# Second layer's top-1 experts run only on their own tokens, through rows scattered in device memory

### What is the reference?

```python
x = L0_attn_ids                                        # (8, 512, 128)
xn = layernorm(x)
s = l0_attn(xn)                                        # linear causal attention
x = x + s * silu(l0_moe(xn))                           # 8 experts, top 2, and a shared one
xn = layernorm(x)
s = l1_attn(xn)                                        # 16 heads, softmax of q and k over 8 channels
                                                       # (the context is summed over all tokens of a row of 512)
h = relu(xn @ W1 + b1);  sel = argmax(softmax(h @ W2 + b2))
y = 0
for e in range(8):
    mask = (sel == e)[..., None]
    y = y + ((xn * mask) @ expert_W[e] + expert_b[e]) * mask
x = x + s * silu(y)
```

### Which lines change?

`l_expert`, `l_prod`, `l_sum` and ScalarE's gate on their sum go. Chunks form three groups, (0,1,2), (3,4,5), (6,7). For each chunk TensorE counts ranks within an expert (`l_rank`), VectorE makes row numbers (`l_pos`), and GpSimd scatters the normalised rows with four indirect DMAs into an internal array `xb` sorted by expert (`l_send`). After the last chunk of a group VectorE makes a table of blocks of 128 rows (`l_table`); SyncE reads it into registers, pads each expert's last block (`pads`) and loads the blocks, four to a quad (`quads_in`). There are 5, 5 and 4 quads, whatever the routing. A quad is transposed, copied, multiplied with the expert's matrix in plain fp32 with addresses from registers, gated, and scattered to token order by four indirect DMAs (`q_tr`, `q_copy`, `q_mm`, `q_silu`, `q_return`). SyncE loads a chunk's gates back (`gates_in`) once all quads of its group have returned; `l_sg` and `l_fin` multiply and add as before. The copies and splits of the expert weights go, some tiles share memory, and the loop is written out.

```diff
+GROUPS = ((0, 1, 2), (3, 4, 5), (6, 7))
+QUADS = tuple((len(b) * NT + E + 2) // 4 for b in GROUPS)
+NQ = sum(QUADS)
+NB = 4 * max(QUADS)
+RW = 132
+CAP = max(len(b) for b in GROUPS) * T + P
+PADS = E * P
+DUMMY = E * P
+XROWS = E * CAP + DUMMY
+TRASH = B * T
...
+        xb = [nc.dram_tensor(f"xb{g}", (XROWS, RW), F32, kind="Internal").ap() for g in range(len(GROUPS))]
+        gtok = nc.dram_tensor("gtok", (GROWS, C), F32, kind="Internal").ap()
...
+        def schedule(head, iteration, tail):
             head()
-            iteration(1)
-            with eng.Fori(2, B - 1) as i:
+            for i in range(1, B - 1):
                 iteration(i)
             tail()
...
+            def pads(g):
+
+                sp.wait_ge(s_end_row, g + 1)
+                _, ends = nc.values_load_multi_w_load_instructions(
+                    end_row[g][0:1, :], engines=(mybir.EngineType.SP,), min_val=0, max_val=E * CAP - P,
+                    skip_runtime_bounds_check_because="counts of tokens")
+                for e in range(E):
+                    at = (g * 2 * E + e) * P
+                    sp.dma_start(xb[g][bass.ds(ends[e], P), :], pad_rows[at:at + P, :]).then_inc(s_pads[g], 16)
+
+            def quads_in(g):
+                sp.wait_ge(s_table, g + 1)
+                n = 4 * QUADS[g]
+                _, at = nc.values_load_multi_w_load_instructions(
+                    x_row[g][0:1, 0:n], engines=(mybir.EngineType.SP,), min_val=0, max_val=XROWS - P,
+                    skip_runtime_bounds_check_because="rows of blocks")
+                if g:
+
+                    for i in range(2):
+                        sp.wait_ge(s_ret[i], returned(i, first_quad(g)))
+                sp.wait_ge(s_dummy_in, 16 * len(GROUPS))
+                sp.wait_ge(s_pads[g], 16 * E)
+                sp.wait_ge(s_scat[g], 16 * NT * len(GROUPS[g]))
+                for j in range(QUADS[g]):
+                    for b in range(4):
+                        sp.dma_start(xq[j][:, b, :], xb[g][bass.ds(at[4 * j + b], P), :]).then_inc(s_xq[j], 16)
+
+            def gates_in(c):
+
+                g = group_of(c)
+                for i in range(2):
+                    sp.wait_ge(s_ret[i], returned(i, first_quad(g + 1)))
+                if c >= 3:
+                    sp.wait_ge(s_sg, c - 2)
+                sp.dma_start(gx[c % 3].rearrange("p (t d) -> p t d", d=C),
+                             gtok[c * T:(c + 1) * T].rearrange("(t p) d -> p t d", p=P)).then_inc(s_gx[c % 3], 16)
+
+            for g in range(len(GROUPS)):
+                at = (g * 2 + 1) * E * P
+                sp.dma_start(xb[g][E * CAP:E * CAP + DUMMY, :], pad_rows[at:at + DUMMY, :]).then_inc(s_dummy_in, 16)
+            pads(0)
+            quads_in(0)
+            gates_in(0)
+            gates_in(1)
+            gates_in(2)
+            pads(1)
+            quads_in(1)
+            store(0)
+            store(1)
+            store(2)
+            gates_in(3)
+            gates_in(4)
+            gates_in(5)
+            pads(2)
+            quads_in(2)
+            store(3)
+            store(4)
+            store(5)
+            gates_in(6)
+            gates_in(7)
+            store(6)
+            store(7)
...
+            def l_rank(c):
+
+                pe.wait_ge(s_mask, c + 1)
+                pe.wait_ge(s_qk_sub, c * NT + NT)
+                pe.wait_ge(s_ones_full, 1)
+                mm(L1[:, R_AT:R_AT + NT * E], tri_r[:, :], mask[:, :, :].rearrange("p t e -> p (t e)"), stop=False)
+                for t in range(NT):
+                    n = NT - t
+                    m = mask[:, t, :].rearrange("p (o e) -> p o e", o=1).broadcast_to([P, n, E])
+                    last = mm(L1[:, R_AT + (t + 1) * E:R_AT + (NT + 1) * E].rearrange("p (j e) -> p j e", e=E),
+                              full_r[:, :], m, start=False, stop=(t == NT - 1))
+                last.then_inc(s_rank, 1)
+
+            e_at = {}
+
+            def q_tr(j):
+                g = group_of_quad(j)
+                i = j - first_quad(g)
+                pe.wait_ge(s_xq[i], filled(i, g))
+                pe.wait_ge(s_silu, EX * min(B, 5 + g + (j >= 2)))
+                if positive(j):
+                    pe.wait_ge(s_xqT, j)
+                transpose_tiles(lambda t: UP[0][:, t * P:(t + 1) * P], lambda t: xq[i][:, t, 0:C], P, P).then_inc(s_q_tr, 1)
+
+            def q_mm(j):
+                g = group_of_quad(j)
+                i = j - first_quad(g)
+                if i == 0:
+
+                    pe.wait_ge(s_table, g + 1)
+                    _, e_at[g] = nc.values_load_multi_w_load_instructions(
+                        e_col[g][0:1, 0:4 * QUADS[g]], engines=(mybir.EngineType.PE,), min_val=0, max_val=(E - 1) * C,
+                        skip_runtime_bounds_check_because="columns of experts")
+                pe.wait_ge(s_xqT, j + 1)
+                if positive(j):
+                    pe.wait_ge(s_gq, j)
+                for b in range(4):
+                    at = e_at[g][4 * i + b]
+                    o = UP[1][:, b * C:(b + 1) * C]
+                    mm(o, ones_s[:, :], row_s[:, bass.ds(at + R_EXP, C)], stop=False)
+                    last = mm(o, xqT[j % 2][:, b * P:(b + 1) * P], wex[:, bass.ds(at, C)], start=False)
+                last.then_inc(s_q_mm, 1)
...
-                l_expert(i - 1, 4)
+                if i in (4, 5):
+                    q_mm(2 * (i - 4))
+                    q_tr(2 * (i - 4) + 1)
                 m_pT(i)
                 l_qT(i - 1)
                 l_ctx(i - 1)
                 a_sT(i + 1)
-                l_expert(i - 1, 5)
+                if i in (4, 5):
+                    q_mm(2 * (i - 4) + 1)
+                if i == 5:
+                    q_tr(4)
                 l_nd(i - 1)
                 a_comb(i + 1)
-                l_expert(i - 1, 6)
-                l_expert(i - 1, 7)
+                if i == 5:
+                    q_mm(4)
                 l_attT(i - 1)
                 l_proj(i - 1)
                 l_xT(i)
...
-                l_expert(B - 2, 2)
                 m_down(B - 1, 6)
+                l_rank(B - 2)
                 m_down(B - 1, 7)
-                l_expert(B - 2, 3)
+                q_tr(5)
                 m_down(B - 1, 8)
-                l_expert(B - 2, 4)
-                l_expert(B - 2, 5)
+                q_mm(5)
+                q_tr(6)
                 l_qT(B - 2)
                 l_ctx(B - 2)
                 m_pT(B - 1)
+                q_mm(6)
+                q_tr(7)
                 l_nd(B - 2)
-                l_expert(B - 2, 6)
-                l_expert(B - 2, 7)
+                q_mm(7)
+                q_tr(8)
                 l_attT(B - 2)
                 l_xT(B - 1)
                 l_proj(B - 2)
+                q_mm(8)
+                q_tr(9)
                 l_hid(B - 1)
                 l_qkv(B - 1, 0)
                 l_logits(B - 1)
-                l_expert(B - 1, 0)
+                q_mm(9)
                 l_qkv(B - 1, 1)
                 l_qkv(B - 1, 2)
-                l_expert(B - 1, 1)
                 l_qkv(B - 1, 3)
-                l_expert(B - 1, 2)
-                l_expert(B - 1, 3)
-                l_expert(B - 1, 4)
-                l_expert(B - 1, 5)
-                l_expert(B - 1, 6)
+                l_rank(B - 1)
                 l_qT(B - 1)
                 l_ctx(B - 1)
-                l_expert(B - 1, 7)
                 l_nd(B - 1)
                 l_attT(B - 1)
                 l_proj(B - 1)
+                for j in range(first_quad(2), NQ):
+                    q_tr(j)
+                    q_mm(j)
...
+            def q_copy(j):
+                act.wait_ge(s_q_tr, j + 1)
+                if positive(j - 1):
+                    act.wait_ge(s_q_mm, j - 1)
+                identity(xqT[j % 2][:, :], UP[0][:, :]).then_inc(s_xqT, 1)
+
+            def q_silu(j):
+                act.wait_ge(s_q_mm, j + 1)
+                if returned(j % 2, j):
+                    act.wait_ge(s_ret[j % 2], returned(j % 2, j))
+                slot = j % 2
+                nc.scalar.activation(gq[slot], UP[1][:, :], ACT.Silu).then_inc(s_gq, 1)
...
+                q_copy(5)
                 m_gate(B - 1)
+                q_silu(5)
+                q_copy(6)
                 l_qT(B - 2)
+                q_silu(6)
+                q_copy(7)
+                q_silu(7)
+                q_copy(8)
                 l_attT(B - 2)
                 l_xh(B - 1)
-                l_gate(B - 2)
+                l_s1(B - 2)
+                q_silu(8)
+                q_copy(9)
                 l_relu(B - 1)
                 l_v(B - 1, 0)
+                q_silu(9)
                 l_v(B - 1, 1)
                 l_exp(B - 1, 0)
                 l_v(B - 1, 2)
...
                 l_exp(B - 1, 3)
                 l_qT(B - 1)
                 l_attT(B - 1)
-                l_gate(B - 1)
+                l_s1(B - 1)
+                for j in range(first_quad(2), NQ):
+                    q_copy(j)
```

(229 more changed lines are left out.)

213 lines of the change are left out of this document (95 added, 118 removed).

### Where does the old version spend its time?

The page is one execution under the profiler, slowest core; times in us unless marked ns, Lnnn a source line. Parts: engine busy times, 40 slices in busy tenths (PEclk is TensorE's granted clock), DMA queues, the critical chain, the costliest instruction groups (busy, mean ns, idle before and its releaser), DMA issues.

```text
span 385.6 us, 6338 instructions
## 1 busy us (share of the span) xinstructions
PE 323.9 (84%) x1658; PEld 255.9 (66%) x1658; DVE 293.2 (76%) x810; ACT 197.2 (51%) x347; POOL 236.1 (61%) x287
## 2 busy tenths in 40 slices
PE   1788659998799969998789968998799969995962
PEld 0556447877678857877678847877678848873741
DVE  2756967699679977799579986799679984896682
ACT  2696426942576326942566426942576427811402
POOL 6247523598448855498348865498347865693192
PEclk9999869999899978999899989999899999998996
DMA  7800000000000000000000000000000000000010
GB/s 233 245 1 0 2 2 0 3 0 2 27 1 3 2 2 27 0 0 0 27 0 0 0 0 27 0 0 0 27 0 0 0 0 27 0 2 0 1 29 27
DMA packets 7270, 6.89 MB, mean 18 GB/s; under 512 B 812, under 2 KB 5828, under 8 KB 7254
## 3 DMA queue, kind: packets, MB, share of 16 engines
q1 hardware_dynamic: 7254, 6.70, 5.8%
HBM read 4.60 MB, written 2.10 MB: 17 GB/s over the span
## 4 chain that ended last, share of the span: by engine, by line
PE 38%; POOL 23%; DVE 14%; issue 12%; ACT 2%; POOLq 1%; DVEq 1%; ACTq 0%
PE bank L301 34%; POOL sum L1502 8%; DVE xn L974 7%; POOL sum L1507 5%; PE bank L311 4%; POOL rs L1447 3%; POOL sel L1512 2%; POOL act_l L1494 2%; DVE prod L1206 1%; DVE st L961 1%; ACT act_s L738 1%; DVE qk L1137 1%; DVE qk_sum L1128 1%; POOL ve L1443 1%; DVE mv L966 1%
## 5 line engine op out<-in xcount | busy, mean ns | idle before, releaser
L1494 POOL TENSOR_TENSOR act_l<-act_c,act_h 128x512 fp32r<-128x512 f32 x64 | 83.8, 1321 | 51.6 <-ACT act_h L685 51.5
L738 ACT ACTIVATE act_s<-bank,vec 128x512 f32<-128x512 f32 x72 | 49.4, 687 | 28.2 <-PE bank L301 25.4
L1074 DVE TENSOR_TENSOR act_c<-act_s,bank 128x512 f32<-128x512 f32 x64 | 43.8, 684 | 26.1 <-PE bank L301 11.8
L1502 POOL TENSOR_TENSOR sum<-prod 128x512 f32<-128x512 f32 x32 | 43.2, 1351 | 17.1 <-DVE prod L1206 17.1
L974 DVE TENSOR_SCALAR xn<-xs,mv,rs 128x128 f32 (+1 forms) x64 | 43.8, 745 | 7.4 <-POOL rs L1447 7.4
L685 ACT ACTIVATE act_h<-act_c 128x512 fp32r<-128x512 f32 x64 | 39.2, 623 | 17.9 <-PE bank L301 14.2
L301 PE MATMUL bank<-row_s,ones_s 128*128 128x512 f32 (+1 forms) x104 | 42.0, 403 | 5.9 <-ACT attT L685 4.8
L1206 DVE TENSOR_TENSOR prod<-bank,mask 128x512 f32<-128x512 f32 x64 | 42.7, 676 | 0.0
L301 PE MATMUL bank<-xh,wup_h 128*128 128x512 f32 x72 | 34.3, 477 | 0.5 <-ACT act_s L738 0.2
L301 PE MATMUL bank<-act_h,wdn_h 128*128 128x512 f32 x72 | 29.8, 414 | 3.3 <-POOL act_l L1494 3.3
L311 PE MATMUL bank<-cst,xn 128*128 128x128 f32 x64 | 12.8, 332 | 23.2 <-DVE xn L974 23.2
(11 more groups left out here) (166 smaller groups left out, 810.6 us busy)
## 6 DMA issues: line engine op xcount, KB each, us to landing
out<-xs SPq DMA_DIRECT2D x8, 256.0 KB, 2.3
wup<-w_up SPq DMA_DIRECT2D x1, 576.0 KB, 3.9
wdn<-w_dn SPq DMA_DIRECT2D x1, 576.0 KB
wex<-w_ex SPq DMA_DIRECT2D x1, 512.0 KB
cst<-consts SPq DMA_DIRECT2D x1, 281.5 KB, 3.0
xs<-x SPq DMA_DIRECT2D x1, 256.0 KB, 2.8
wqkv<-w_qkv SPq DMA_DIRECT2D x1, 192.0 KB
wpj<-w_pj SPq DMA_DIRECT2D x1, 64.0 KB, 3.3
```

Of the source, the lines that this page charges most:

```text
L738: nc.scalar.activation(act_s[k][:, :], UP[k % 2][:, :], ACT.Silu, bias=vec[:, V_UP + e:V_UP + e + 1]).then_inc(s_silu, 1)
L1074: v.tensor_tensor(act_c[k % NC][:, :], act_s[k][:, :], CB[:, :], ALU.mult).then_inc(s_scaled, 1)
L1494: g.tensor_tensor(act_l[k % NR][:, :], src[:, :], act_h[k % NR][:, :].bitcast(F32), ALU.subtract).then_inc(s_act_l, 1)
L1502: g.tensor_tensor(sum4[b][:, :, :], prod[b][:, 0], prod[b][:, 1], ALU.add).then_inc(s_sum4, 1)
```

### How long did it take before?

| | |
|---|---|
| median of 3 runs | 386.65 us (385.05 to 388.86) |
| the profiled execution's own time; its span | 387.41 us; 385.6 us |
| granted TensorE clock, mean | 0.948 of full speed |
| PE, weight loads, VectorE, ScalarE, GpSimd busy | 84%, 66%, 76%, 51%, 61% |
| chain that ended last | PE 38%, GpSimd 23%, VectorE 14%, issue 12% |
| instructions | 6338 |

### What happened to the run time?

Run time went up by 14.5%.

The changed kernel takes 443.45 us (442.70 to 445.87, 4 runs) against 385.85 us before beside it: 1.1445 times as long, 95% interval 1.1392 to 1.1497. It is slower by 58 us; 379 us was forecast, 355 to 406 us. Times of experiments that come without a range are of one run.

The account below looks back on a forecast made before the run. No engine alone bounded the 43.7 us pass, but a chain through GpSimd's sums and VectorE's normalisation; after the change VectorE's program would. 386.65 - 52 (passes) + 8 (quads, returns) + 36 (end) = 379 us, range 355 to 406.

Parts of the forecast that it names:

- 44 us saved in the passes: Loop passes: seven passes save about 52 us, and quads and returns in them and the tail give back about 8 us.
- The step that failed first: Loop pass: with mask products gone, VectorE's program sets the pass at 36 us instead of 43.7; seven passes save about 52 us.
- the 7.5 us: Loop pass: what the change was to take off each 43.7 us pass, leaving 36 us set by VectorE's program.
- The second term mis-sized: Passes and tail: two passes and the tail carry quads and returns, which give back about 8 us of the saving.
- The third: End of the kernel: a series of 70 us after the last transposed normalisation instead of 34 us, 36 us more.
- The price of an indirect DMA: GpSimd: no row priced it; 1.2 us taken, between a summing step of 0.75 us and the store's 2.3 us to landing.
- Four sends and the delayed return: End, after chunk 7's attention and ranking: four sends and a delayed return in series, 10 us.
- The stretch from the last chunk's statistics to its first send: End: about 14 us of attention and ranking for chunk 7, counted after the last transposed normalisation.
- Landing, pads and block loads: End, after sends and delayed return: landing, pads and block loads with 24 register reads, 9 us.
- The first quad: End, after the block loads: the last group's first quad, 3 us.
- Multiplication, addition and store: End, after returns, landing and gates: multiply, add and store, 6 us.
- The way to the other side: GpSimd: an indirect DMA nearer 2 us, last returns and sends 20 us more, passes lose 5 us: 404 us; slower by over 1%, chance 0.34.

### Why was the prediction wrong?

**Main cause.** The routed experts added 54 us to the end of the program, and the passes ahead of it gained nothing to pay for that. The end, from the last chunk's statistics to the finish, took 92.1 us against 38.3 us; the seven passes before it took 298.4 us against 295.0 us; the start was 1 us shorter. With the routing of the last group (chunks 6 and 7) left out the end took 50.7 us and the kernel 405.25 us, so 41.4 of the 54 us are that group's trip: scatter, pads, block loads, quads, scatter back and gate loads, which can't begin before the last chunk's experts are known and has nothing behind it to hide under. The forecast of 379 us had 44 us saved in the passes and 36 us added to the end; of the 64 us by which it missed, some 47 us are the passes and 18 us the end.

**The step that failed first: that VectorE's program sets a pass, so that taking its mask products away brings a pass from 43.7 to about 36 us and saves 52 us in all.** VectorE's busy time fell as foreseen, from 35.4 to 28.1 us in a quiet pass (one without tables, quads and returns), but the pass fell only to 41.4 us, because VectorE's idle time grew. With all routed experts left out, ranks and scatters too, a pass still took 38 to 39 us with 27 us of VectorE's work, and the whole kernel 356.45 us. All the second layer's expert work together had thus been worth some 30 us; the rest of it had filled time in which engines waited for one another. The chain that ended last in the kernel before went mostly through TensorE (38% of the span), GpSimd (23%) and VectorE (14%); which of these waits holds a pass at 38 to 39 us was not isolated. The forecast took the sum of one engine's work for the pass, although VectorE had been idle for 8.3 of the 43.7 us. Nor were the 7.5 us a sum of its prices: eight products of 0.68 us less 1.6 us of new operations make 3.8 us, and the rest was given no price. That VectorE's busy time came out near the forecast, 7.3 us lower, was in part luck.

A part of what was missing is TensorE's clock. In quiet pass 2 TensorE waited 2.0 and 2.1 us just ahead of the pass, and was granted 0.50 of full speed, 1.2 GHz, for its first 5.5 us; the pass took 41.4 us. Pass 4 was granted 2.4 GHz throughout and took 39.3 us with two quads of work on top. In the run without ScalarE's wait for a returned buffer the same pass 4 had a mean clock of 0.93 and took 41.5 us. So some 2 us of a pass go with the clock; even 39.3 us is 3 us above the 36 us forecast.

**The second term mis-sized: 8 us given back by quads and returns in the passes.** Between the kernel without experts (264.2 us for seven passes) and the changed one (298.4 us) lie 34 us. The two quiet passes pay 2.2 us each for ranks, positions and sends, which the forecast had in its 36 us; at that price for all seven (an estimate) they make 16 us, and 18 us are left against the 8 us. Against the kernel without experts, the two passes in which VectorE makes a table of blocks pay 6.4 us and 13.1 us; the second of these also has twelve returns. In the first, TensorE waited 4.5 us for VectorE's `pT` where it waited 1.2 us in a quiet pass. The pass with eight returns and no table pays 6.0 us. Storing each quad with one plain DMA, where four indirect ones had been, made the two passes with returns 4.5 and 3.2 us shorter, and all seven 5.3 us. The rest was not split further.

**The third: the end, 36 us longer by forecast and 54 us by measurement.** The price of an indirect DMA was right: the end's sixteen returns go out every 1.26 us (0.96 us on the engine, 0.30 us between), against 1.2 us assumed. Four sends and the delayed return took 9.6 us up to the issue of the last, where 10 us were assumed. Other terms were too small:

- The stretch from the last chunk's statistics to its first send, where attention and ranks run, took 25.9 us; it was set at 14 us from some 5 us later on, plus 4 us of waits, 23 us in all.
- Landing, pads and block loads were set at 9 us and took 15.4 us, 13 us of that after the landing at 387.3 us, because SyncE issues eight pads one after another (5.5 us) and only after the gate loads of the group before (1.5 us). Putting pads and block loads ahead of those gate loads, the last gate loads ahead of stores, and the last returns ahead of additions took 7.8 us off the end (435.65 us).
- The first quad took 5.7 us and not 3. While TensorE waited 7.7 us for its block loads the granted clock was 0.50, 1.2 GHz, and it stayed there. The quad's transposes and matmuls took 4.0 us of TensorE at that clock, and as much work of earlier quads took 2.2 us at 2.4 GHz.
- Multiplication, addition and store were set at 6 us and took 11.4 us to the finish. Of these, 4.9 us are a wait in SyncE's closing, after the last store has landed. The profile puts it down to TensorE's sequencer. It took 3.0 us without the last group's routing, 1.5 us with plain stores for the returns, and 0.2 us without routed experts and in the kernel before: with 64, 46 and no DMAs issued from GpSimd, where the changed kernel has 88. What happens in it no run shows.

**The way to the other side** was named as an indirect DMA of nearly 2 us, with 404 us. The sign came out so, but not by that: each one cost about what was assumed. What they cost by their place was not in the sum: they stand in GpSimd's program ahead of work that others wait for. With 14 plain stores for the 56 scattered returns the kernel took 423.0 us, 20 us less, 15.5 us of that in the end. That is still some 35 us more than the kernel before.

**What was not the cause.** Writing out the loop alone, in the kernel before, gave 0.9964 times the time (0.9913 to 1.0014). ScalarE's two waits of 9 to 11 us for a returned buffer are not the main cause either: with both taken away the kernel took 444.86 us, the same. In the pass VectorE then waited 9.7 us for GpSimd, where it had waited 10.3 us for ScalarE. The wait ahead of the last chunk did cost: the end became 4.5 us shorter. But the start and the passes were 6.9 us longer in that run, 3.7 us of it in two passes with a lower granted clock (0.93 and 0.92 instead of 1.00).

The Trainium skill, page "DMA: Bandwidth & Descriptors", section "Anatomy of one DMA — SWDGE (gpsimd) path", gives about 2.0 us as the fixed cost of one DMA from GpSimd. The trace agrees for the landing: 2.2 us for a scattered return. On GpSimd itself, each scatter of 128 rows took 0.96 us in this trace and held all work behind it.

### What carries over to other kernels?

Before taking work out of a pass that no engine fills, run the kernel with that work left out altogether: here this would have shown that some 30 us was all there was to win. A saving that needs data to go through device memory must be charged its whole series of issues and landings once for the last piece, where nothing hides it, and every indirect DMA must be charged to the engine that issues it and to the work that stands in order behind it. When a wait is taken away, look whether the next wait in line has the same length before counting it as won.

### What did the runs show of the hardware?

VectorE's normalisation of four tiles (subtract and multiply, 128x128 each) took 2.89 us in the kernel before, while GpSimd was adding; in the changed kernel, after a quiet pass and with GpSimd idle, four took 1.12 us, and beside GpSimd's indirect DMAs 1.31 us. Beside GpSimd's subtractions of 1.28 us each in the first layer four took 3.05 us, single ones between 0.33 and 1.33 us:

```profile
135.02 1.12 DVE L1179 TENSOR_SCALAR xnr<-xs,mv,rs 128x128 f32<-128x128 f32 x4 [1.55 <-POOL rs L1685]
...
144.52 3.05 DVE L1179 TENSOR_SCALAR xn<-xs,mv,rs 128x128 f32<-128x128 f32 x4 [0.86 <-POOL rs L1685]
...
264.12 1.31 DVE L1179 TENSOR_SCALAR xnr<-xs,mv,rs 128x128 f32<-128x128 f32 x4 [1.55 <-POOL rs L1685]
```

The first of these lines has GpSimd idle beside it, the second GpSimd's `act_l` from 144.45 us on, the third GpSimd's first return from 264.28 us on. The Trainium skill, page "SBUF — State Buffer", section "SBUF: two separate sides", says that VectorE in some forms and GpSimd lock a shared pair of ports against each other for a whole instruction; these lengths agree with that for GpSimd's arithmetic, and show hardly any of it for its DMA issue. No run here isolates it.
